# Reordering the context matmuls and the last softmax steps of a two-block attention kernel

**Profile.** The page is one execution under the profiler, slowest core; times in us unless marked ns, Lnnn a source line. Parts: engine busy times, 40 slices in busy tenths (PEclk is TensorE's granted clock), DMA queues, the critical chain, the costliest instruction groups (busy, mean ns, idle before and its releaser), DMA issues.

```text
span 74.6 us, 1647 instructions; the slowest of 8 cores (71.8 to 74.6 us)
## 1 busy us (share of the span) xinstructions
PE 63.0 (84%) x649; PEld 52.8 (71%) x649; DVE 46.7 (63%) x123; ACT 32.7 (44%) x64; POOL 29.2 (39%) x47
## 2 busy tenths in 40 slices
PE   0792789999999998999999999999999799996000
PEld 0780467898799985889788799899998365885000
DVE  0035699335993322475599439599899794498960
ACT  3423061040597902354156108059995722049610
POOL 6460206089200396000034220693978399203200
PEclk9999955999999999999999999999999999999955
DMA  0999899500000000000000000000000000000275
GB/s 5 280 209 186 167 284 351 209 0 0 0 9 0 0 9 0 0 0 9 4 0 0 0 0 0 0 0 0 0 0 9 4 0 9 0 0 0 86 280 197
DMA packets 2167, 4.30 MB, mean 58 GB/s; under 512 B 368, under 2 KB 368, under 8 KB 2160
## 3 DMA queue, kind: packets, MB, share of 16 engines
q1 hardware_dynamic: 1872, 3.93, 18.5%
q10 hardware_dynamic: 288, 0.27, 1.1%
HBM read 3.15 MB, written 1.05 MB: 56 GB/s over the span
## 4 chain that ended last, share of the span: by engine, by line
PE 72%; DVE 11%; DMA 7%; issue 2%; POOL 2%; DVEq 1%; ACT 1%; SPq 0%
PE psum L477 16%; PE psum L256 10%; PE psum L419 8%; PE psum L303 8%; DMA xs<-x 7%; PE psum L369 5%; PE psum L498 4%; DVE gn_raw L582 4%; PE psum L395 3%; PE psum L376 3%; PE psum L453 3%; PE psum L466 2%; PE psum L331 2%; DVE result L842 2%; PE psum L502 2%
## 5 line engine op out<-in xcount | busy, mean ns | idle before, releaser
L1022 POOL TENSOR_TENSOR gn_rstd<-gn_var,half_neg 128x1 f32<-128x1 f32 x6 | 3.3, 557 | 21.2 <-DVE gn_var L604 15.8
L477 PE MATMUL psum<-w_hi,yn_hi 128*128 128x256 f32 x32 | 9.4, 294 | 0.0
L477 PE MATMUL psum<-w_hi,yn_lo 128*128 128x256 f32 x32 | 9.0, 282 | 0.0
L477 PE MATMUL psum<-w_lo,yn_hi 128*128 128x256 f32 x32 | 9.0, 281 | 0.0
L1069 POOL TENSOR_SCALAR xs<-ys,out_base 128x512 f32<-128x512 f32 x4 | 6.8, 1698 | 3.1 <-issue 3.1
L582 DVE BATCH_NORM_STATS2 gn_raw<-xs 128x6 f32<-128x512 f32 x4 | 2.7, 688 | 5.8 <-DMA xs<-x 5.8
L477 PEld LDWEIGHTS psum<-w_hi,yn_hi 128*128 128x128 f32 x32 | 6.0, 188 | 0.2
L477 PEld LDWEIGHTS psum<-w_lo,yn_hi 128*128 128x128 f32 x32 | 6.1, 190 | 0.0
L1059 POOL TENSOR_TENSOR w_lo<-w,w_hi 128x768 fp32r<-128x768 f32 x2 | 3.6, 1816 | 6.3 <-ACT w_hi L902 6.3
L582 DVE BATCH_NORM_STATS2 gn_raw<-psum 128x6 f32<-128x512 f32 x7 | 4.9, 697 | 1.8 <-PE psum L419 1.0
L477 PEld LDWEIGHTS psum<-w_hi,yn_lo 128*128 128x128 f32 x32 | 6.0, 188 | 0.0
(11 more groups left out here) (157 smaller groups left out, 177.3 us busy)
## 6 DMA issues: line engine op xcount, KB each, us to landing
xs<-x SPq DMA_DIRECT2D x4, 256.0 KB, 5.4
w<-w_qkv SPq DMA_DIRECT2D x1, 768.0 KB, 9.3
out<-result SPq DMA_DIRECT2D x3, 256.0 KB, 2.1
w<-w_kv SPq DMA_DIRECT2D x2, 256.0 KB, 6.5
w0q<-w_q SPq DMA_DIRECT2D x1, 256.0 KB, 8.4
p<-w_proj SPq DMA_DIRECT2D x1, 256.0 KB, 8.1
wo<-w_out SPq DMA_DIRECT2D x1, 256.0 KB, 9.1
out<-result ACTq DMA_DIRECT2D x1, 256.0 KB, 2.1
```

Of the source, the lines that this page charges most:

```text
L477: mm = pe.matmul(kv_bank(g, t), lhsT=y_part[:, c, tile(t)], rhs=w_part[:, c, g * KV:(g + 1) * KV], start=c == 0 and t % 2 == 0 and y_part ...
L1022: pool.tensor_tensor(gn_rstd[:, s, c:c + 1], gn_var[:, s, c:c + 1], half_neg[:, :], ALU.pow).then_inc(gn_rstd_ready[s][c], 1)
```

**Timings so far.**

| | before |
|---|---|
| median of 3 runs | 76.38 us |
| the profiled execution | 76.45 us |
| its span on the slowest core | 74.6 us |
| TensorE matmul busy | 63.0 us (84%) |
| VectorE busy | 46.7 us (63%) |
| ScalarE busy | 32.7 us (44%) |
| GpSimd busy | 29.2 us (39%) |
| share of the chain that ended last: TensorE, VectorE | 72%, 11% |

**Computes.**

```python
# block 0: q, k, v of a group norm; k softmaxed over positions; context, output, projection
x = x + proj(att(k0, v0, q0))
# block 1, of a group norm of that x; HEADS = 8, head_dim = 32
q = softmax(q.reshape(b, HEADS, head_dim, n), axis=-1)   # over positions
k = softmax(k.reshape(b, HEADS, head_dim, n), axis=-2)   # over the 32 channels of a head
ctx = einsum('bhdn,bhen->bhde', k, v)
out = einsum('bhde,bhdn->bhen', ctx, q).reshape(b, c, h, w)
out = einsum('bchw,oc->bohw', out, w_out) + b_out[None, :, None, None]
return x + group_norm(out, gn2_w, gn2_b)
```

**Change tried.** TensorE, VectorE (the other engines' programs stay as they are):

- Group 0's whole context (units 0 and 1) stands ahead of the last k1/v1 tile; before, only unit 0 did.
- `ctx_out(0)` follows the last tile directly, and units 2 and 3 of group 1's context follow it; before, unit 1 of group 0 and unit 2 stood ahead of `ctx_out(0)` and unit 3 behind it.
- The high part of the third output block stands ahead of the context of units 4 and 5; its low part and one matmul of the fourth block stand between that context and `ctx_out(1)`, two matmuls of the fourth behind it.
- On VectorE the last unit's maximum is followed by its subtraction and by `n_low(0)`; the sum and the reciprocal of unit 4 come after these.

```diff
-            def o_high(h, j, g):
-                for q_part in (q1_hi, q1_lo):
+            def o_high(h, j, g, q_parts=(q1_hi, q1_lo)):
+                for q_part in q_parts:
...
                     if u == last and t == t0 + n - 1:
-                        context(0, range(1))
+                        context(0, range(A_UNITS))
                     for c in range(CH):
                         mm = kv(1, t, c)
                 mm.then_inc(kv_mm, 1)
-            context(0, range(1, A_UNITS))
-            context(1, range(A_UNITS, last - 2))
             ctx_out(0)
-            context(1, range(last - 2, last - 1))
+            context(1, range(A_UNITS, last - 1))
...
             for h, j in o_blocks[:2]:
                 o(h, j, 0)
+            o_high(*o_blocks[2], 0)
             context(1, range(last - 1, last + 1))
-            o_high(*o_blocks[2], 0)
+            o_low(*o_blocks[2], 0)
+            o_high(*o_blocks[3], 0, (q1_hi,))
             ctx_out(1)
-            o_low(*o_blocks[2], 0)
-            o(*o_blocks[3], 0)
+            o_high(*o_blocks[3], 0, (q1_lo,))
+            o_low(*o_blocks[3], 0)
...
-            for u in range(A_UNITS, len(UNITS)):
+            for u in range(A_UNITS, last):
                 k1_maximum(u)
                 k1_total(u - 1)
                 k1_shift(u)
                 k1_reciprocal(u - 1)
+            k1_maximum(last)
+            k1_shift(last)
             dve.wait_ge(q1_rsum_ready, 1)
             n_low(0)
+            k1_total(last - 1)
+            k1_reciprocal(last - 1)
             k1_total(last)
             k1_reciprocal(last)
```

**After the run.** The kernel now needs 0.95% more time.

The changed kernel took 77.03 us (median of 20 runs, 76.29 to 80.62) against 76.28 us for the kernel before (20 runs, 75.44 to 77.21). The ratio is 1.0095 with a 95% interval of 1.0067 to 1.0122: about 0.7 us slower. The ratios here leave out runs in which one die was disturbed.

A forecast was written before the change was run, and what follows sets the result against it. TensorE was taken to set the pace, running almost without a gap to its last output matmul. 0.45 less 0.05 less 0.05 gave about 0.35 us saved, from 76.38 to 76.0 us, range 75.4 to 76.7.

The forecast's parts named there:

- The last product stays near 61.25, just ahead of the contexts: VectorE's product for unit 5: early subtraction offsets most of the later last maximum; product near 61.25, contexts at 61.5 us.
- the way to the slow side: VectorE: n_low(0) waits for n_hi(0) ahead of unit 4's sum; product about 62.2, TensorE waits 0.7 us, 76.7 us total.
- 0.45 us of 0.49 saved: TensorE's gaps ahead of group 0's output matrix (0.16 us) and first output block (0.33 us): first goes, second nearly whole.
- 0.05 for a new wait: TensorE, group 0's second unit: GpSimd's product ends at 56.85, wanted at about 56.83; with the start, 0.05 us lost.
- Up to 0.1 us of new wait: TensorE behind group 1's output matrix: n_hi(1) takes about 0.6 us against 0.46 us of covering work.
- That the early subtraction helps: VectorE, last unit: subtracting ahead of unit 4's sum gives back most of the last maximum's delay of about 0.45 us.
- The tail follows unchanged: After group 1's blocks, which start at about 63.85 instead of 64.20 us, the tail follows unchanged.

**Why the prediction was wrong.**

The main cause of the slower kernel is VectorE's new order. (A time "+x" counts from the start of group 0's context; the stage is the time from there to the first statistics of the output. GpSimd makes the softmax product of unit 4, VectorE that of unit 5, "the last product", and TensorE's contexts of both units need them.) Unit 4's sum stands behind n_low(0), which waits for ScalarE's n_hi(0). The late sum delays GpSimd's product of unit 4 by 1.0 us. VectorE's last product must wait for that one and so starts 0.13 us behind the start of GpSimd's next addition, which stretches it from 0.43 to 0.84 us. It ends 1.0 us later than before, and TensorE waits 0.37 us ahead of the last unit's context. With VectorE's order alone the kernel was slower still (ratio 1.0189, interval 1.0104 to 1.0275; the stage 9.62 us against 8.57). With TensorE's order alone the stage took 8.67 us; with both, 9.22. Of the 0.65 us lost in the stage, 0.1 come with TensorE's order and 0.55 from adding VectorE's to it. Two edits of the changed kernel each show the path: with the last product freed from the wait for GpSimd's the stage took 8.67 us, so all of the 0.55 were back; with GpSimd's additions moved behind the last product, and nothing else changed, it took 8.81 us.

The forecast was 76.0 us, 0.35 us faster, with 75.4 to 76.7 as the range; 77.03 us was measured, about 0.7 us slower than before. Point by point:

- **"The last product stays near 61.25, just ahead of the contexts": this step failed, and it decided the sign.** From the start of group 0's context that is +4.88; it ended at +5.86. The early subtraction was counted, and the sum of unit 4, moved behind a wait of another engine, was not carried on to GpSimd and back in the sum. That the product is twice as long in its new place could not be read off a row of 0.43 us.
- **The same mechanism was named as the way to the slow side**, with n_low(0) ahead of unit 4's sum, a product at about 62.2 and a wait of 0.7 us, 76.7 us in all. Its mechanism was the one that happened. Counted from before's start of the context the product ended at 62.23 (56.37 + 5.86). It was taken for the unlikely case where it was the plain order of the program. Its price was off twice: TensorE waited 0.37 us in place of 0.7, and the 0.35 us of gain from which the 76.7 started weren't there, so the time was too low.
- **"0.45 us of 0.49 saved" ahead of the first output block, less 0.05 for a new wait:** 0.19 us was saved in all. The gap ahead of the output matrix went, but the new wait ahead of the context's second half took its place: TensorE started 0.15 us behind the end of GpSimd's product (55.76 to 55.91), and in the trace with TensorE's order alone it idled 0.16 us there, three times the 0.05. So the output matrix came at +1.89 instead of +2.08, n_hi(0) at +2.60 instead of +2.78, 0.18 us sooner and not 0.4, and the gap ahead of the block, which hangs on n_hi(0), only fell from 0.33 to 0.19 us.
- **"Up to 0.1 us of new wait" for n_hi(1):** with TensorE's order alone the contexts of units 4 and 5 came at +5.33 instead of +5.02, as the third block's high part (0.46 us) now stood ahead of them and the first block was only 0.17 us earlier. What hung on them came 0.31 us later: n_low(1) started at +7.59 instead of +7.28. The wait for n_hi(1) was about as forecast: group 1's first matmul started 0.32 us behind the one ahead of it, where 0.24 is usual, and at +7.61 instead of +7.67. What was left out is that from there to the first statistics 1.06 us passed instead of 0.90, so these came at +8.67 instead of +8.57. The part of the forecast that TensorE's order carried, 0.35 us faster, was thus 0.1 us slower.
- **That the early subtraction helps:** it had nothing to help. With VectorE's old order and TensorE's new one the last product ended at +4.85, 0.48 us before TensorE's contexts at +5.33, although the last maximum started 0.3 us later than before (0.45 was forecast). Kept alone, with the sum back ahead of n_low(0), it pushed n_low(0) back by 0.19 us and the stage took 8.81 us instead of 8.67.
- **"The tail follows unchanged"** held: 7.2 us from the first statistics to the end in both.

The Trainium skill, page "SBUF — State Buffer", section "Who interferes with whom", says that a VectorE instruction with two SBUF inputs contends with a GpSimd instruction that reads SBUF. The runs agree: the product takes 0.42 us when no addition has begun and up to 0.84 us when one has. That page's section "SBUF: two separate sides" also has the loser blocked for the other's whole instruction. Here the measurement differs: the first addition's record lasts 1.57 us, and the product that it held up was done 0.97 us after its start.

What stays open: the division of the loss rests on the stage alone. The timed ratios of the edited kernels have intervals of 0.5% to 0.9% to either side and set only one of them clear of the changed kernel (1.0067 to 1.0122): the one with GpSimd's additions moved (0.9855 to 1.0034). With unit 4's sum put back ahead of n_low(0) the ratio (1.0097, 1.0045 to 1.0148) was as high as the changed kernel's, above what its stage of 8.81 us explains, and with TensorE's order alone (1.0056, 1.0003 to 1.0109) a cost outside the stage isn't excluded.

**What to carry to other kernels.**

Before an instruction is moved behind another engine's wait, follow its result through every engine that takes it, and ask what starts just then: here the path went over GpSimd and back, and came out beside an addition, which made the last step take twice as long. Look for slack before shortening a step: with TensorE's new order the last product was done 0.48 us before it was used, so its early subtraction could bring nothing. And where the whole time moves by a microsecond from what lies elsewhere, measure the stage on all cores; there a difference of 0.1 us was clear.

**What the runs showed of the hardware.**

VectorE's product (two SBUF inputs, 128x256) ended 0.96 to 0.97 us after the start of GpSimd's addition (128x512, SBUF to SBUF) in all kernels in which it began within 0.54 us of that start, wherever in them it began:

| kernel | product starts after the addition's start | takes | ends after it |
|---|---|---|---|
| changed | 0.13 us | 0.84 us | 0.97 us |
| VectorE's order alone | 0.13 us | 0.84 us | 0.97 us |
| sum back ahead of n_low(0) | 0.29 us | 0.68 us | 0.97 us |
| TensorE's order alone | 0.39 us | 0.57 us | 0.96 us |
| before | 0.54 us | 0.43 us | 0.97 us |

In the kernel before it may have started just late enough by itself; the other four have starts 0.26 us apart and one end. The reading that fits is that the addition holds the product back for about 0.54 us from its own start, after which the product takes its 0.42 us. The addition's record goes on: in the changed kernel the first of the two lasted 1.57 us and the second 2.06 us (shortest, median, longest in ns; first and last start in us):

```profile
L1073 POOL TENSOR_SCALAR xs<-ys,out_base x2: 1565/1810/2056, 60.2 to 61.7; 128x512 f32<-128x512 f32 x2
```

Whether the hold ends before the addition does, or the record runs on past the addition's reads, the traces don't show.

In the other order the addition was the one held up. Where the product began 0.12 us ahead of it, the product took 0.42 us and the first addition 2.26 us. Where the additions waited for the last product, the first of them began 0.18 us behind VectorE's next instruction, q_lo (also two SBUF inputs, 128x512), which took its usual 0.68 us, and the addition took 2.45 us. That cost nothing here, as no other engine waited for the additions. So in these traces the one that starts first holds up the other, and it pays to let the one on the critical path be first.
